# Attention denominators of two of four token segments from a mask product in two one-pass halves

**Profile.** The page is one execution under the profiler, slowest core; times in us unless marked ns, Lnnn a source line. Parts: engine busy times, 40 slices in busy tenths (PEclk is TensorE's granted clock), DMA queues, the critical chain, the costliest instruction groups (busy, mean ns, idle before and its releaser), DMA issues.

```text
span 176.9 us, 3158 instructions; the slowest of 8 cores (175.8 to 176.9 us)
## 1 busy us (share of the span) xinstructions
PE 167.7 (95%) x988; PEld 143.7 (81%) x988; DVE 139.2 (79%) x352; ACT 127.9 (72%) x321; POOL 80.9 (46%) x111
## 2 busy tenths in 40 slices
PE   7899999999999999999999989999899999999990
PEld 7777987888987989887989866999777678888890
DVE  6678978878888898988898978897899484566374
ACT  2377856886986796886787876657692389999572
POOL 2365625876584877584737553500378220000030
PEclk9999999999999999999999999999999999999999
DMA  4799934000005000000000000000000000000002
GB/s 100 208 266 345 285 99 163 5 0 2 0 11 167 6 0 0 0 6 0 0 0 4 0 0 2 0 4 0 6 0 0 0 0 4 0 0 0 2 29 94
DMA packets 2905, 7.98 MB, mean 45 GB/s; under 512 B 452, under 2 KB 1220, under 8 KB 2760
## 3 DMA queue, kind: packets, MB, share of 16 engines
q1 hardware_dynamic: 2744, 7.75, 14.9%
q10 hardware_dynamic: 144, 0.02, 0.1%
HBM read 7.25 MB, written 0.52 MB: 44 GB/s over the span
## 4 chain that ended last, share of the span: by engine, by line
PE 80%; DVE 8%; DMA 3%; ACT 3%; issue 2%; POOL 2%; DVEq 0%; POOLq 0%; ACTq 0%
PE bank L918 9%; PE bank L923 9%; PE bank L593 8%; PE bank L699 5%; PE bank L700 4%; PE bank L649 4%; PE bank L708 4%; PE bank L658 4%; PE bank L622 4%; PE bank L624 4%; PE bank L623 4%; PE bank L677 4%; PE bank L581 4%; DMA vec<-vecs 3%; PE bank L616 2%
## 5 line engine op out<-in xcount | busy, mean ns | idle before, releaser
L341 POOL TENSOR_TENSOR hlo<-hf,hhi 127x256 fp32r<-127x256 f32 x28 | 20.6, 741 | 11.3 <-DVE hf L334 10.3
L529 POOL TENSOR_TENSOR wlo<-wall,whi 128x512 fp32r<-128x512 f32 (+1 forms) x12 | 14.3, 1194 | 15.4 <-ACT whi L439 15.4
L460 ACT ACTIVATE bank<-bank 128x256 f32<-128x256 f32 x32 | 11.7, 365 | 11.3 <-PE bank L593 10.8
L393 DVE SCALAR_TENSOR_TENSOR alo<-bank,ahi 128x512 fp32r<-128x512 f32 x32 | 19.7, 681 | 0.1
L502 ACT ACTIVATE ahi<-bank 128x512 fp32r<-128x512 f32 x32 | 16.5, 604 | 3.6 <-PE bank L708 3.6
L593 PE MATMUL bank<-sq,ones 128*128 128x256 f32 x64 | 18.8, 395 | 0.2 <-ACT sq L454 0.2
L324 DVE TENSOR_TENSOR hhi<-xc,bank 127x256 fp32r<-127x256 f32 x32 | 13.4, 419 | 6.7 <-ACT bank L465 6.4
L699 PE MATMUL bank<-hhi,whi 128*128 128x256 f32 x64 | 16.9, 300 | 0.1
L516 POOL TENSOR_TENSOR sq<-xc 128x256 f32<-128x256 f32 x10 | 6.1, 612 | 23.6 <-PE bank L593 12.1
L622 PE MATMUL bank<-ahi,whi 128*128 128x256 f32 (+1 forms) x52 | 16.6, 318 | 0.0
L624 PE MATMUL bank<-alo,whi 128*128 128x256 f32 (+1 forms) x52 | 15.9, 306 | 0.0
(11 more groups left out here) (167 smaller groups left out, 500.7 us busy)
## 6 DMA issues: line engine op xcount, KB each, us to landing
fw<-fpack SPq DMA_DIRECT2D x1, 2816.0 KB, 18.2
wall<-wpack SPq DMA_DIRECT2D x3, 448.0 KB, 3.9
wall<-wpack SPq DMA_DIRECT2D x4, 320.0 KB, 6.5
xt<-x SPq DMA_DIRECT2D x2, 256.0 KB, 5.7
emb<-embed SPq DMA_DIRECT2D x2, 256.0 KB, 6.2
out<-ob SPq DMA_DIRECT2D x4, 128.0 KB, 1.8
wall<-wpack SPq DMA_DIRECT2D x1, 256.0 KB, 8.1
wall<-wpack SPq DMA_DIRECT2D x1, 192.0 KB, 5.3
```

The source lines that it names most:

```text
L341: engine.tensor_tensor(feats(hlo)[:, seg(s)], product, feats(hhi)[:, seg(s)], ALU.subtract).then_inc(lo_done[s], 1)
L393: dve.scalar_tensor_tensor(alo[:, m, tile(t)], bank(4 * t + m), 0.0, ahi[:, m, tile(t)], ALU.max, ALU.subtract).then_inc(rlo_done, 1)
L529: pool.tensor_tensor(wlo[:, l % 2, cols], wall[:, l % 2, cols], whi[:, l % 2, cols], ALU.subtract).then_inc(done, 1)
```

**Old kernel.**

| | before |
|---|---|
| median of 3 runs | 179.32 us (178.64 to 180.07) |
| time of the profiled execution | 178.64 us |
| its span (slowest core, core 3) | 176.9 us |
| TensorE busy | 167.7 us, 95% |
| VectorE busy | 139.2 us, 79% |
| ScalarE busy | 127.9 us, 72% |
| GpSimd busy | 80.9 us, 46% |
| TensorE's share of the chain that ended last | 80% |

**Reference program.**

```python
qp = jax.nn.elu(q) + 1.0
kp = jax.nn.elu(k) + 1.0
kv = jnp.einsum('bshd,bshm->bhmd', kp, v)
ksum = jnp.sum(kp, axis=1)
z = 1.0 / (jnp.einsum('blhd,bhd->blh', qp, ksum) + EPS_ATTN)
return jnp.einsum('blhd,bhmd,blh->blhm', qp, kv, z)
```

**Modification.** For segments 2 and 3 the sum of the keys no longer goes into the matrix. VectorE copies it into a column `ksum`; ScalarE writes `ksum * qp` rounded to fp32r into `ahi` (free at that time), and VectorE writes what rounding left into `alo`. TensorE multiplies both by `maskr`, the mask of zeros and ones, as two fp32r products. Segments 0 and 1 stay as they were. VectorE's `dve_fold_add` for the next layer moves behind the third `dve_add_attn`, and the first `dve_low_max` moves ahead of `dve_kvt`. GpSimd's last `pool_f_lo` of a layer waits for the second remainder.

```diff
+            dve.tensor_copy(ksum[:, :], bank(KVSUM)[:, D:D + 1]).then_inc(ksum_done, 1)
...
+        def dve_qk_lo(l, s):
+            dve = nc.vector
+            dve.wait_ge(qkhi_done, exact_dens(l, s))
+            dve.scalar_tensor_tensor(alo[:, 0, seg(s)], qp[:, seg(s)], ksum[:, :], ahi[:, 0, seg(s)], ALU.mult, ALU.subtract).then_inc(qklo_done, 1)
...
+        def act_mask():
+            act = nc.scalar
+            act.wait_ge(cst_in, 16)
+            act.activation(maskr[:, :], mask, ACT.Copy).then_inc(mask_set, 1)
+        def act_qk_hi(l, s):
+            act = nc.scalar
+            act.wait_ge(ksum_done, l + 1)
+            act.wait_ge(qp_done, TILES * l + s // SPT + 1)
+            act.activation(ahi[:, 0, seg(s)], qp[:, seg(s)], ACT.Copy, scale=ksum[:, :]).then_inc(qkhi_done, 1)
...
         def pe_den(l, s):
...
+            if exact_den(s):
+                pe.wait_ge(mask_set, 1)
+                pe.wait_ge(qkhi_done, exact_dens(l, s))
+                pe.matmul(bank(DEN[s])[:, 0:SEG], maskr[:, :], ahi[:, 0, seg(s)], start=True, stop=False)
+                pe.wait_ge(qklo_done, exact_dens(l, s))
+                pe.matmul(bank(DEN[s])[:, 0:SEG], maskr[:, :], alo[:, 0, seg(s)], start=False, stop=True).then_inc(den_mm, 1)
...
                     pool_w2_lo(l)
+                    if l > 0:
+                        pool.wait_ge(qklo_done, (SEGS - 2) * (l + 1))
                     pool_f_lo(new[2:])
...
                         act_f_hi(f_slots(l - 1)[2:])
+                    for s in range(SEGS):
+                        if exact_den(s):
+                            act_qk_hi(l, s)
                     act_ln_den(l, 0)
...
                     dve_kv_masks(l)
-                    if l < L - 1:
-                        dve_fold_add(l + 1, 0)
+                    dve_low_max(new[:1])
+                    dve_qk_lo(l, 2)
                     dve_kvt(l)
-                    dve_low_max(new[:1])
+                    dve_qk_lo(l, 3)
                     dve_qz(l, 0)
...
                     dve_add_attn(l, 2)
+                    if l < L - 1:
+                        dve_fold_add(l + 1, 0)
                     dve_add_attn(l, 3)
```

More of the change, by code:

```diff
@@ L110, in encoder_ffn @@
         xn0 = qp
+        ksum = sb("ksum", [P, 1], F32, lay)
+        maskr = sb("maskr", [P, P], F32R, lay)
         kbc, kvm, kvt = sb("kbc", [P, P], F32, lay), sb("kvm", [P, P], F32, lay), sb("kvt", [P, P], F32, lay)
@@ L150, in encoder_ffn @@
         kbc_done, kvm_done, kvt_done, kvo_done = sems("kbc_done kvm_done kvt_done kvo_done")
+        ksum_done, mask_set, qkhi_done, qklo_done = sems("ksum_done mask_set qkhi_done qklo_done")
         lnden_done, rz_done, qz_done = sems("lnden_done rz_done qz_done")
@@ L366, in dve_kv_masks, with exact_den, exact_dens @@
             dve.tensor_tensor(kvm[:, :], bank(KVSUM)[:, 0:D], mask, ALU.mult).then_inc(kvm_done, 1)
+            dve.tensor_copy(ksum[:, :], bank(KVSUM)[:, D:D + 1]).then_inc(ksum_done, 1)
+        def exact_den(s):
+            return s >= 2
+        def exact_dens(l, s):
+            return (SEGS - 2) * l + s - 2 + 1
+        def dve_qk_lo(l, s):
+            dve = nc.vector
+            dve.wait_ge(qkhi_done, exact_dens(l, s))
+            dve.scalar_tensor_tensor(alo[:, 0, seg(s)], qp[:, seg(s)], ksum[:, :], ahi[:, 0, seg(s)], ALU.mult, ALU.subtract).then_inc(qklo_done, 1)
         def dve_kvt(l):
@@ L655, in pe_den @@
             pe = nc.tensor
-            pe.wait_ge(kbc_done, l + 1)
-            pe.wait_ge(qp_done, TILES * l + s // SPT + 1)
-            pe.matmul(bank(DEN[s])[:, 0:SEG], kbc[:, :], qp[:, seg(s)], start=True, stop=True).then_inc(den_mm, 1)
+            if exact_den(s):
[4 more added lines that the diff above has]
+                pe.matmul(bank(DEN[s])[:, 0:SEG], maskr[:, :], alo[:, 0, seg(s)], start=False, stop=True).then_inc(den_mm, 1)
+            else:
+                pe.wait_ge(kbc_done, l + 1)
+                pe.wait_ge(qp_done, TILES * l + s // SPT + 1)
+                pe.matmul(bank(DEN[s])[:, 0:SEG], kbc[:, :], qp[:, seg(s)], start=True, stop=True).then_inc(den_mm, 1)
         def pe_kvt(l):
@@ L1328, in _ @@
                         act_constants()
+                        act_mask()
                     act_w2_hi(l)
```

**Outcome.** The edit cost 0.59% of the run time.

| | before | after |
|---|---|---|
| median of 22 runs | 179.00 us | 179.87 us |
| ratio after to before, 95% interval | | 1.0059 (1.0038 to 1.0080) |
| span of a core in the profiled execution, median of cores 0 to 3 / cores 4 to 7 | 176.5 / 176.3 us | 177.3 / 177.3 us |
| ScalarE busy, core 3 | 127.9 us | 131.0 us |
| VectorE busy, core 3 | 139.2 us | 142.4 us |

The change made the kernel slower by 0.59%, 1.06 us of 179.0 (0.68 to 1.43). The medians are over all 22 runs; the ratio leaves out the slow ones, in which one half of the cores ran at a lower clock or one run was far above the others.

What follows compares the result with a forecast made beforehand. It took TensorE as nearly full in the attention stage, with an equally long chain through ScalarE and VectorE at its end. 179.3 + 0.45 us, minus a little for the first layer, gave 179.5 us, range 178.0 to 180.7.

Steps and rivals of the forecast that it cites:

- TensorE's work: Attention stage: two fp32r products (0.24 us) replace each fp32 denominator (0.43), 0.19 us off each of eight, 1.5 us in all.
- two scalings of about 0.35 us: On ScalarE before the first Ln: they fill 0.46 us of idle time and push every Ln and Exp back some 0.25 us.
- The cancellation: Before the residual adds: lateness from ScalarE reaches VectorE's adds and variance and cancels what TensorE gains; no size given.
- The fold addition: Moved 0.56 us addition ahead of VectorE's last residual add: first normalised segment about 0.15 us later, +0.45 us over 3 layers.
- The first layer: It may keep a little of the gain, as no maximum of low halves is in VectorE's way; no size given.
- The last layer: No fold addition there: counted zero, since its third `qz` is late by what its products gain.
- GpSimd's wait: The waiting of GpSimd's low halves costs nothing, since GpSimd has slack before its squares.
- The way to the other side: Late scalings hold up the third denominator, VectorE 0.6 us behind in four layers: 2.4 us lost, 181.7 us; slower: chance 0.08.

**Why the prediction was right in its number and wrong in several steps.**

The main cause: ScalarE's two scalings stand ahead of the first Ln of the denominators and take 0.91 us together, in a place where 0.49 us were free: they cannot start before the sum of the keys is copied, 0.90 us after the last key-sum product, and the Ln used to start at 1.39 us. The first Ln comes 0.32 us late, and through Ln, Exp and `qz` 0.19 us of that reach the feed-forward in each of the first three layers. With these scalings alone added to the kernel before (and the copy of the key sum that they read), the first three layers each got 0.19 us longer and the last 0.17, and the time rose by 0.43% (0.27 to 0.6); with them left out of layers 1 to 3 of the changed kernel, layers 1 and 2 each got 0.29 us shorter.

- The time. 179.5 us was forecast: 0.45 us over 179.3, less a little for the first layer, so 0.2 us over its base. Medians of 179.87 against 179.0 were measured, and a ratio that makes 1.06 us. The time lies in the range of 178.0 to 180.7; the loss is over twice the 0.45 us and about five times the 0.2.
- TensorE's work. The forecast took 0.19 us from each of eight denominators. With scalings and remainders left out, two split denominators take 4 x 0.12 us where the fp32 ones took 0.86, and the first output product starts 0.38 us sooner: that step held. In the changed kernel they wait for the remainders and take 0.76 us, and the first output product starts 0.02 us sooner; that most of the gain would turn into waiting was forecast too. The Trainium skill, page "FP8 and Floating Point Precision", section "TensorE Precision Notes", says that true fp32 takes four passes through the array. The trace agrees about, with 0.43 us against 0.12 for the one-pass product.
- ScalarE. The forecast had two scalings of about 0.35 us fill 0.46 us of idle time and push every Ln and Exp back by some 0.25 us. The cause is right and the sizes were off: a scaling takes 0.50 us and the pair 0.91, the first Ln came 0.32 us late and the third `qz` 0.19 (the forecast had some 0.2 there). The idle time was not the room that counted: it was 0.40 to 1.65 us by layer (core 3), and the Ln was late by the same 0.32 in all four.
- The cancellation. The forecast let that lateness cancel against TensorE's gain before the residual adds. This step failed. In the first three layers the first output product did start as early as before (-0.02 us), but the third `qz`, which waits for ScalarE's Exp, was 0.19 us late, and so was the first residual add, which stands behind it in VectorE's list. TensorE's gain does not reach either. The lateness went on unchanged to the first feed-forward product.
- The fold addition. The forecast gave it the 0.15 us per layer that it counted, for want of idle time ahead of the last residual add. This step failed too, and its size does not follow from the forecast's own terms: 0.56 us of addition in 0.52 us of idle time, with VectorE 0.2 us late, make 0.24. That add waits for the last output product, which is 0.19 us late itself, and the moved addition ends just as it comes: with the scalings alone and the fold addition at its old place, the add starts at the same 6.38 us. Its price is nothing.
- The first layer. The forecast took a little off for it, as no maximum of low halves is in VectorE's way there. That failed: it lost 0.19 us like the next two. No row gives the size, some 0.25 us if 179.3 + 0.45 is to come to 179.5.
- The last layer. The forecast counted zero, by the same cancellation; it lost 0.20 us. There both additions are at work: without the scalings it was 0.12 us over before, without the remainders also 0.12, without both 0.20 under. In this layer TensorE makes all four denominators ahead of the product for `kvo`, so the remainders hold up the output products too: the first starts 0.20 us later than before the change, and 0.18 earlier without the remainders.
- GpSimd's wait. The forecast called it free, and layer 0, which lacks it, is late by the same 0.19 us as the layers that have it.
- The way to the other side. The forecast named a third denominator held up by the late scalings, with VectorE 0.6 us behind in every layer. That did not come: the third Ln follows with no idle time on ScalarE, and VectorE is 0.19 us late at the third `qz` (0.29 in the last layer).

So the forecast of 3 x 0.15 us came near to the 0.77 us that the four layers lost because two wrong terms stood in for one: the cancellation took away the loss that was there, and the fold addition put in one that was not. That the number fits is luck to that extent.

**What to carry to other kernels.**

A chain of TensorE steps without "issue" time (time in which the engine waited for nothing that the profile shows) does not show that TensorE alone sets the stage: a second chain of nearly the same length can run beside it, as the one through ScalarE and VectorE did here. Before work is moved from a full engine to one with idle time, look at whether the new work stands ahead of or behind the first link of that second chain. And the room for it counts from when its input is there: here 0.49 us for 0.91 us of work, however long the engine had idled. The saving of 0.38 us on TensorE was worth 0.12 us in two layers and 0.20 in the last, even free of charge.

When an operation is priced by its neighbours of the same size, its operands have to be the same too: the 0.37 us of an Ln with a fixed bias did not give the time of a scaling whose factor is a column.

**What the runs showed of the hardware that was not expected.**

A ScalarE operation over 256 columns took longer with its factor read from a column; this is the view of the key sum's tile on core 3 after the change (line, engine, operation, tiles, count: shortest, median and longest ns).

```profile
L513 ACT ACTIVATE ahi<-qp,ksum x8: 492/500/508, 21.7 to 103.4; 128x256 fp32r<-128x256 f32 x8
...
L370 DVE COPY ksum<-bank x4: 146/148/148, 21.5 to 102.8; 128x1 f32<-128x1 f32 x4
```

The scalings took 500 ns each; an Ln of the same 256 columns, with a fixed bias and on another memory, took 368 before. No run here parts the column operand from the other differences between the two. Nearer rows put some 0.09 us on it: a Square of 256 columns from tile to tile with no column operand took 414 ns in the same trace, and a Gelu from a bank to an fp32r tile took 476 with a column as its factor, against 384 for a Copy without one; the functions differ too. Rows of both kinds stood in the trace of the kernel before (414, 476 and 386 ns). The Trainium skill, page "ScalarE: Activation LUTs", section "What ACT_TABLE_LOAD costs", puts an operation with one such column operand at 280 ns plus 0.833 ns per column, by which 256 columns would be 493 ns (an estimate from that page). The trace's 500 agrees.
